# The first choice's rows are added onto the residual by the transfer that loads them

## The diff under test

The first choice's rows no longer go to `xd` over SyncE's queue. GpSimd issues their transfers, behind its last scatters, with `accum_op` add and the residual `x_sb` as the destination. VectorE makes one addition for each tile, of the second choice's rows, after both transfers of the tile. The second choice's loads and the stores are as before.

```diff
-            sp.wait_ge(s_scattered[0], scattered(NB + 1))
-            sp.wait_ge(s_scattered[1], scattered(NB))
-            for i in range(TILES):
-                sp.dma_start(xd[:, i, :, :].rearrange("q j d -> q (j d)"), parts[0, i]).then_inc(s_first_in[i], 16)
             for i in range(TILES):
                 sp.wait_ge(s_summed, i + 1)
                 sp.dma_start(out_v[i], x_sb[:, i, :, :].rearrange("q j d -> q (j d)")).then_inc(s_out_stored, 16)
...
                 scatter(b)
+
+            pool.wait_ge(s_scattered[0], scattered(NB + 1))
+            pool.wait_ge(s_scattered[1], scattered(NB))
+            for i in range(TILES):
+                nc.gpsimd.dma_start(x_sb[:, i, :, :].rearrange("q j d -> q (j d)"), parts[0, i],
+                                    accum_op=ALU.add).then_inc(s_first_in[i], 16)
...
-            def pair(i):
-
+            for i in range(TILES):
                 dve.wait_ge(s_first_in[i], 16)
                 dve.wait_ge(s_second_in[i], 16)
-                nc.vector.tensor_tensor(xd[:, i, :, :], xd[:, i, :, :], xhT[:, i, :, :],
-                                        ALU.add).then_inc(s_pair_summed, 1)
-
-            pair(0)
-            for i in range(TILES):
-                if i + 1 < TILES:
-                    pair(i + 1)
-                dve.wait_ge(s_pair_summed, i + 1)
-                nc.vector.tensor_tensor(x_sb[:, i, :, :], x_sb[:, i, :, :], xd[:, i, :, :],
+                nc.vector.tensor_tensor(x_sb[:, i, :, :], x_sb[:, i, :, :], xhT[:, i, :, :],
                                         ALU.add).then_inc(s_summed, 1)
```

More of the change, by code:

```diff
@@ L247, in build @@
         s_second_in = [sem(f"s_second_in{i}") for i in range(TILES)]
-        s_pair_summed = sem("s_pair_summed")
         s_summed = sem("s_summed")
```

## The computation

```python
def ffn(x):
    probs = softmax(x @ gate_w.T)
    topk_scores, topk_idx = top_k(probs, 2)
    topk_scores = topk_scores / sum(topk_scores)
    combine = zeros((T, 8)).at[arange(T)[:, None], topk_idx].set(topk_scores)
    h = relu(einsum('td,ehd->teh', x, w1) + b1)
    expert_out = einsum('teh,edh->ted', h, w2) + b2
    return einsum('ted,te->td', expert_out, combine)

x = x + state_space(layernorm(x))
x = x + ffn(layernorm(x))
```

## Baseline

| | us |
|---|---|
| median of 3 runs | 323.68 (323.68 to 326.27) |
| the profiled execution's own time | 324.63 |
| its span | 322.8 |
| TensorE busy | 225.8 |
| GpSimd busy | 183.7 |
| VectorE busy | 145.6 |
| ScalarE busy | 144.7 |

### Profiler output for the unedited kernel

The page is one execution under the profiler, slowest core; times in us unless marked ns, Lnnn a source line. Parts: engine busy times, 40 slices in busy tenths (PEclk is TensorE's granted clock), DMA queues, the critical chain, the costliest instruction groups (busy, mean ns, idle before and its releaser), DMA issues.

```text
span 322.8 us, 4404 instructions
## 1 busy us (share of the span) xinstructions
PE 225.8 (70%) x1176; PEld 177.9 (55%) x1176; DVE 145.6 (45%) x445; ACT 144.7 (45%) x271; POOL 183.7 (57%) x204
## 2 busy tenths in 40 slices
PE   3127989492258999998787878778787877879000
PEld 2117974240147888886575756657575666657000
DVE  3999458987995233322313132222313132233075
ACT  2043611762033177775554646555464645555000
POOL 1992000303228757777777777777777777776200
PEclk9999999978555799999999999999999999999655
DMA  7930000350021211112111111211121111111298
GB/s 263 461 149 0 2 0 0 89 174 1 3 25 35 52 44 51 51 50 59 50 50 54 55 51 50 59 50 50 50 58 52 50 51 56 53 51 51 88 389 326
DMA packets 18428, 26.24 MB, mean 81 GB/s; under 512 B 7312, under 2 KB 11536, under 8 KB 18288
## 3 DMA queue, kind: packets, MB, share of 16 engines
q0 software_dynamic: 5056, 10.69, 11.9%
q1 hardware_dynamic: 11920, 12.74, 11.2%
q10 hardware_dynamic: 1440, 2.67, 2.3%
HBM read 16.51 MB, written 9.58 MB: 81 GB/s over the span
## 4 chain that ended last, share of the span: by engine, by line
POOL 42%; DVE 15%; issue 15%; PE 14%; DMA 8%; ACT 3%; ACTq 1%; DVEq 0%; POOLq 0%; SPq 0%
POOL y L407 21%; POOL xr L399 20%; DMA xhT<-y 3%; PE bank L947 3%; DVE xh L615 2%; PE bank L1085 2%; PE bank L940 2%; DMA x_sb<-x 2%; ACT xh L452 2%; DMA xr<-xg,idx 2%; DVE stats L584 2%; PE bank L1093 2%; DVE R L787 1%; PE bank L1063 1%; DMA y<-ys,target 1%
## 5 line engine op out<-in xcount | busy, mean ns | idle before, releaser
L524 ACT ACTIVATE hsb<-bank,wst 128x256 f32<-128x256 f32 x156 | 70.7, 474 | 79.6 <-PE bank L1085 79.6
L1085 PE MATMUL bank<-xgT,wst 128*128 128x256 f32 x312 | 84.7, 395 | 29.2 <-DVE xgT L833 29.2
L399 POOL DMA_INDIRECT xr<-xg,idx x78 | 79.0, 1013 | 30.6 <-issue 23.5
L407 POOL DMA_INDIRECT y<-ys,target x78 | 77.4, 993 | 28.1 <-issue 22.9
L1085 PEld LDWEIGHTS bank<-xgT,wst 128*128 128x128 f32 x312 | 54.5, 194 | 47.1 <-issue 39.1
L844 DVE TENSOR_SCALAR ys<-bank,xr 128x128 f32<-128x128 f32 x78 | 23.8, 346 | 120.2 <-DMA y<-ys,target 111.9
L1093 PE MATMUL bank<-hsb,wst 128*128 128x256 f32 x312 | 75.5, 386 | 0.0
L1093 PEld LDWEIGHTS bank<-hsb,wst 128*128 128x128 f32 x312 | 57.3, 193 | 6.5
L518 ACT ACTIVATE wst<-w_sb 128x1029 f32 x39 | 41.3, 1062 | 9.9 <-issue 8.7
L838 DVE TENSOR_SCALAR yT<-bank,wst 128x256 f32<-128x256 f32 x39 | 18.6, 476 | 13.2 <-PE bank L1093 13.2
L1063 PE MATMUL bank<-O,R 128*128 128x12 f16 (+1 forms) x128 | 13.8, 257 | 11.2 <-DVE O L779 8.8
(11 more groups left out here) (143 smaller groups left out, 199.6 us busy)
## 6 DMA issues: line engine op xcount, KB each, us to landing
w_sb<-wall SPq DMA_DIRECT2D x1, 4116.0 KB, 16.8
x_sb<-x SPq DMA_DIRECT2D x4, 512.0 KB, 6.8
xg<-xh SPq DMA_DIRECT2D x8, 256.0 KB, 2.7
xd<-y SPq DMA_DIRECT2D x8, 256.0 KB, 6.8
xhT<-y ACTq DMA_DIRECT2D x8, 256.0 KB, 7.2
out<-x_sb SPq DMA_DIRECT2D x8, 256.0 KB, 4.7
xr<-xg,idx POOLq DMA_INDIRECT x78, 2.6
y<-ys,target POOLq DMA_INDIRECT x78, 2.3
```

The lines of the kernel that those rows point to most:

```text
L399: nc.gpsimd.indirect_dma_start(out=xr[:, b % RING, u, :], out_offset=None, in_=xg, in_offset=bass.IndirectOffsetOnAxis(ap=idx[:, UB * b + ...
L407: nc.gpsimd.indirect_dma_start(out=y2, in_=ys[:, b % 2, u, :], in_offset=None, out_offset=bass.IndirectOffsetOnAxis(ap=target[:, UB * b + ...
L524: nc.scalar.activation(hsb[:, c, :], bank[c][:, 0:B], ACT.Relu, bias=wst[:, k % 2, WST - 1 - HC + c:WST - HC + c]).then_inc(s_hidden, 1)
L1085: mm(bank[c][:, 0:B], wst[:, k % 2, c * P:c * P + P], xgT[:, k % 2, :], start=True, stop=True).then_inc(s_hidden_product, 1)
```

## Timing with the edit

| | before | after |
|---|---|---|
| median, us | 323.9 (4 runs) | 332.49 (4 runs, 331.53 to 332.87) |
| the profiled execution's own time, us | 324.63 | 332.12 |
| its span, us | 322.8 | 330.3 |
| tail: first issue of the last loads to the end of the span, us | 322.8 - 303.78 = 19.0 | 330.3 - 304.02 = 26.3 |

What follows compares the result with a forecast made beforehand. The prediction took the DMA engines to bound the kernel's end, from the last scatter through loads, additions and stores. It summed 323.7 - 1.3 (VectorE) + 5.4 (the accumulation's second read) = 327.8 us, range 322 to 333.

Steps and rivals of the forecast that it cites:

- That the DMA engines bound the end: From last scatter through loads, additions and stores: DMA engines are the bound, full from 308 us on at 392 to 404 GB/s.
- The credit of 1.3 us for VectorE: At the kernel's end: removing eight additions, 5.5 us of VectorE, gains only the last addition and a little backlog, minus 1.3 us.
- That GpSimd's issues cost little: First choice's loads: 8 issues take some 10 us from 303.8, ending near 314, before the last load's arrival till now (316).
- The 5.4 us for the second read: First choice's accumulating loads: also reading the residual passes another 2.1 MB through the same engines, at 392 GB/s costing 5.4 us.

## Review

### Why the prediction was right in kind and wrong in size

The prediction was 327.8 us: 323.7, less 1.3 for VectorE, plus 5.4 for the accumulation's second read. Measured were 332.49 us, 8.6 above the median before, of which the traces place 7.3 us in the tail, the stretch from the first issue of the last loads to the end of the span (19.0 us before, 26.3 after). The measured time was inside the stated range of 322 to 333, but the change cost more than twice the 4.1 us forecast.

**The main cause.** Accumulating onto SBUF holds the DMA engines twice as long per byte, in a stretch that these engines bound. With the loads moved to GpSimd's queue but without accumulation the kernel kept its time (ratio 1.0004) and those 2.10 MB took 5.88 us of engine time (the time of their packets over all 16 DMA engines); with accumulation they took 11.75 us. The difference, 5.9 us, is most of the 7.3 us by which the tail grew. Accumulating half of the tiles gave half of the loss, a tail of 22.5 us between 19.0 and 26.3. Plain loads with a plain copy of the residual beside each gave 25.7 us.

**That the DMA engines bound the end** was right. They were full at 362 to 404 GB/s before (the prediction quoted 392 to 404 and left out the stretch of 362), and with eight of the sixteen additions taken out, which leaves the first choice's rows out of the output, and the loads unchanged, the tail went only from 19.0 to 18.8 us.

**The credit of 1.3 us for VectorE** was the first step that failed. It counted the last addition and some backlog, from the reading that VectorE's queue ran dry at about the time when the transfers did. That reading was loose: the last addition ended at 319.4 us, only then was the last store issued, and the span ran to 322.8. The run with one addition a tile showed 0.2 us of tail and no gain in the medians (ratio 1.0013, 0.998 to 1.0046): VectorE merely waited for loads that came no sooner, and the stores that could start earlier found the engines already full. In the changed kernel VectorE waited 22.0 us for the accumulated tiles.

**That GpSimd's issues cost little** was right, though for a better reason than was given: the prediction took 1.3 us an issue from the indirect scatters, some 10 us for eight. Direct transfers issued plainly took 0.55 us each, the eight accumulating ones 7.3 us in all, and moving the loads to that queue alone lengthened the tail by 0.3 us, as much as two profiles of the changed kernel differ. The 316 us against which the prediction held those issues is when the seventh tile's load had arrived, not the last one's.

**The 5.4 us for the second read** was right in that the accumulation costs the engines about what a second transfer of its size costs, and too small; its size is the second step that failed, and the larger one. Of the 4.5 us between the forecast loss of 4.1 and the measured 8.6, the credit accounts for 1.1 (1.3 less 0.2) and this term for 2.1 (7.3 and the 0.2 that VectorE gave, less 5.4); the other 1.3 is what the medians show and the tail doesn't. The prediction took 2.1 MB at the rate of a full stretch, 392 GB/s, as if the engines never paused.

Even a plain second transfer cost more than that here: the tail was 19.0 us before, 19.3 with the loads on GpSimd's queue, 25.7 with the plain copies added and one addition a tile, 26.3 with the accumulation. The step of 6.4 us for the copies is 5.5 us of engine time and 0.9 us in which not all engines worked.

Over the tail the net growth from before to the changed kernel, by engine time, is: 5.9 us more for the accumulating packets themselves; 0.85 us more for the other two queues, whose packets took 12.28 us beside the accumulation and 11.43 us beside plain loads on GpSimd's queue; 0.2 us for the move to that queue; and 0.4 us more in which not all engines worked. Together 7.3 us, within rounding. Replacing the second read by a plain copy of the residual from SBUF to SBUF gave a tail of 25.7 us, 0.6 less than the accumulation: as a price, "a second transfer of the same size" is nearly exact.

The Trainium skill, "Collectives: The Full Stack", The bandwidth ceiling, puts the halved rate of a ReduceScatter beside an AllGather, measured there at a ratio of 1.93, down to two source reads per chunk and not to the addition. The trace agrees in size for this other kind of transfer: 163 ns for an accumulating packet beside 88 ns for a plain one on another queue that moved as many bytes in as many packets, and 179 to 205 GB/s for accumulating transfers alone beside 362 to 404 GB/s for plain ones. The nearly equal price of the plain copy fits that reading, but no run here separates the read of the residual from the adding itself.

**What stays open.** Tail and medians differ by about a microsecond: the change cost 8.6 us, and 8.9 us when measured again, in the medians, while the tails say 7.3 and 7.6. The start of the tail scatters by 3.6 us among profiled executions of kernels that are alike up to there, and the interval of the ratio, 1.019 to 1.0298 of 323.9 us or 6.2 to 9.7 us, holds the tail's figure. Whether a part of that microsecond is real was not settled.

### What to carry to other kernels

An addition folded into a transfer isn't free: price it as a second transfer of the same size, and, as the 5.4 us forecast and the 6.4 us measured for a plain one show, allow for the time in which the engines aren't all full. Use it where the DMA engines have room. Here they were full until the last stores and VectorE had time to spare, so the change moved work from the engine with room to the ones without. Before crediting a shorter compute chain, look at the DMA share beside it: where it was at 1.0 here, fewer additions only turned into waits.

### What the runs showed of the hardware

- An accumulating transfer from HBM onto SBUF, 2 KB a partition, ran at 179 to 205 GB/s when alone with full engines, and a packet took 163 to 167 ns on average, in company or not. The profile counts its bytes once (2.10 MB), so the GB/s falls while the DMA share stays at 1.0 to 1.1: share and rate have to be read together.
- The same rows on the same queue came as 640 packets in the tail without accumulation and as 1152 with it. The plain ones held the engines for 147 ns each, and per byte they cost what ScalarE's queue cost (5.88 and 5.94 us for 2.10 MB).
- GpSimd issued a direct transfer of 256 KB in 0.55 us, a little over half of the 0.97 us of an indirect one of 128 rows. Issuing the eight accumulating ones took 7.29 us in all, the plain ones 4.40 us.
